# Tanh gate, written-out engine orders and held-back loads in a fused attention block on eight cores

## Chip, cores and metric

One Trainium2 chip, all 8 cores. Each core computes 256 of the 1024 query rows of one of two batches, on its own; there is no communication. The metric is the device time of one execution, in microseconds (us), of the slowest core. All data is float32 in HBM.

## What is computed

```python
x = attention(ln(x, ln1), ln(x, ln1), Wq1, Wkv1, Wo1, bo1) + x     # 16 heads of 16, 1024 keys
x = attention(ln(x, ln2), context, Wq2, Wkv2, Wo2, bo2) + x        # 77 keys
h = ln(x, ln3) @ Wff1 + bff1                                       # 256 -> 2048
lin, gelu = split(h, 2)
x = (lin * (gelu * sigmoid(1.702 * gelu))) @ Wff2 + bff2 + x       # geglu
# second layer: one more attention over the 77 context rows, one head of 256
x = rms_norm(softmax(Q K^T / 16) V @ Wfc^T + bfc + x, norm_w)
```

## The kernel before

Each core holds the whole batch's x (128 partitions x 8 tiles of 256) for the keys, its own two query tiles first. Work is cut into units with short names, each of which is filled by TensorE into a PSUM slot and drained by ScalarE or VectorE.

**Setup.** Statistics of x on VectorE (line 1007), the root on POOL (lines 343 and 344), the norms of two tiles of each half on VectorE (line 1000) and two on ScalarE (line 788). T1 transposes them, KP and QP are the key and query products, VP the values. `tops` bounds the scores from squared weights (`squares` on ScalarE, lines 798 to 800) and gives the scale `fit` and `unfit` on VectorE (lines 1041 to 1053). Keys are split in two float16 halves: khi (ScalarE, line 815) and klo (VectorE, line 1058). DMAs of 64 KB each copy rows of them into kst, a stacked form (line 275): the khi copies are issued by SP, but for one of each half of group 0, which ScalarE issues (line 829), the klo copies by POOL. The rest of kst holds a constant, which is set by VectorE (line 1228) for group 0 and by POOL in two parts (lines 352 and 359) for group 1.

**Steps.** Eight steps (two query tiles, four head groups), of four quarters each. S gives the scores by query (line 541) of a later step, whose maximum VectorE reduces (line 1088), POOL halves (lines 372 to 376) and QM adds to the queries. `transposed` (line 570) gives the scores by key, ScalarE takes the exponential (line 878), `weigh` (line 590) multiplies with the values, and TO turns the result for its division. The units of the second attention of query tile 0 (TA, O, ON, K2P, K2S, V2, T2, Q2P, Q2S, S2, QM2, ST2, PV2, TO2) and L1K are put between quarters of steps 4 to 7 (EXTRA).

**The end.** After `attended`, the same units of query tile 1 run between the feed-forward units of tile 0: FF (16 matmuls of 128x128, line 432) fills two banks, G (line 927) is the gate on ScalarE, H (line 1187) the product with the linear half on VectorE, and N (line 708) the matmuls with Wff2. T2 and T3 turn the normed rows. Then come the feed-forward units of tile 1 and the second layer (L1G, L1V, LS, LE, LT, LV, LQ, LN).

**What sets the order.** One list, SCHEDULE, is walked by TensorE, ScalarE and VectorE alike; only T1 of the second half is drained out of turn (DRAINED_FIRST, ahead of the first KP). Each engine runs its queue in order. A unit's PSUM slot is not chosen: it is the next in a ring of 4 slots in the setup, 2 in the steps and 3 at the end, and its filling waits until the unit that held the slot is drained:

```python
for u, slots in SCHEDULE:
    if slots:
        s = turn_of % slots
        turn_of = s + 1
        RING[u] = (s, held[s])
        held[s] += 1
```

`warm` (line 744) issues matmuls whose result nobody reads: 34 at the start, 1 to 3 ahead of seven units.

**Loads.** SP issues x in four parts with half of Wkv1 after the second, and at once behind them the other half of Wkv1, sel, ctxT, Wq2 and Wkv2 (lines 291 to 295). It then waits for khi, with the loads of rows and of the second layer between the copies of group 0 and of group 1.

## Time and profile before

| | us |
|---|---|
| runs | 164.57, 164.65, 164.99; median 164.65 |
| the profiled execution | 164.27 |
| its span, slowest core (core 1) | 161.4 |
| spans of the cores | 157.8 to 161.4 |
| TensorE matmul / weight load busy | 137.1 / 92.0 |
| VectorE / ScalarE / POOL busy | 89.1 / 86.8 / 30.5 |

The span runs from the first to the last instruction of a core; the execution's own time has 2.9 us more around it. A row of the timeline or the groups names its line in the kernel, the engine, the operation, and output<-input; in square brackets stands the idle time ahead of it and what ended that. DVE is VectorE, ACT ScalarE, PE TensorE's matmuls, PEld its weight loads, POOL GpSimd, SP the DMA queue's engine; a q behind a name is its sequencer. The granted clock is the share of 2.4 GHz that TensorE had, 0.50 being 1.2 GHz.

### The profile page before, as it was taken

The numbers are of one execution on the slowest core, as the hardware profiler recorded it, in microseconds if no ns is written. First come the engines' busy times: TensorE is split into PE (matmuls) and PEld (weight loads), VectorE is DVE, ScalarE is ACT, GpSimd is POOL, SyncE is SP. The second block draws the span as 40 slices with busy tenths as digits, with TensorE's granted clock in tenths as the row PEclk, the third lists the DMA queues.
The fourth block names the chain that finished last, engine by engine and source line by source line (L and its number), as shares of the span: only waits on it lengthen the run. The fifth ranks groups of instructions, "written<-read, shape, count | busy, mean of one in ns | idle before, by whom it ended". The sixth has DMA issues, their size and how long they took to land.

```text
span 161.4 us, 3895 instructions; the slowest of 8 cores (157.8 to 161.4 us)
## 1 busy us (share of the span) xinstructions
PE 137.1 (85%) x1542; PEld 92.0 (57%) x1542; DVE 89.1 (55%) x171; ACT 86.8 (54%) x163; POOL 30.5 (19%) x74
## 2 busy tenths in 40 slices
...
GB/s 109 200 262 254 3 67 131 161 289 144 105 285 326 226 4 6 0 4 0 4 0 4 0 4 0 4 0 4 0 2 4 0 0 6 0 0 0 0 0 65
DMA packets 8081, 10.79 MB, mean 67 GB/s; under 512 B 1152, under 2 KB 7168, under 8 KB 7808
## 3 DMA queue, kind: packets, MB, share of 16 engines
...
q0 software_dynamic: 256, 0.52, 1.5%
...
## 4 chain that ended last, share of the span: by engine, by line
PE 50%; DVE 15%; issue 11%; ACT 10%; DMA 6%; POOL 5%; SPq 1%; DVEq 0%; POOLq 0%; ACTq 0%
PE ps L432 29%; DMA x<-in_x 6%; DVE mm L1088 5%; PE ps L708 4%; PE ps L590 4%; ACT probs L878 4%; PE ps L541 3%; PE ps L570 2%; DVE tok L1000 2%; PE ps L608 1%; ACT qm L869 1%; PE ps L682 1%; PE ps L614 1%; DVE mm L1163 1%; POOL res L366 1%
## 5 line engine op out<-in xcount | busy, mean ns | idle before, releaser
L878 ACT ACTIVATE probs<-ps,unfit 128x512 f32<-128x512 f32 x64 | 40.4, 686 | 12.0 <-PE ps L570 11.8
L1088 DVE TENSOR_REDUCE mm<-ps 128x2 f32<-128x1024 f32 x32 | 38.8, 1221 | 13.0 <-PE ps L541 12.3
L590 PE MATMUL ps<-probs,v 128*32 128x128 f32 x512 | 20.4, 278 | 2.0 <-ACT outT L884 1.7
L432 PE MATMUL ps<-tok,wff 128*128 128x128 f32 x128 | 15.7, 277 | 0.0
L590 PEld LDWEIGHTS ps<-probs,v 128*32 128x32 f32 x512 | 12.2, 109 | 5.9 <-ACT probs L878 3.1
L744 PE MATMUL ps<-ones_b 128*128 128x512 bf16 x48 | 14.5, 452 | 1.2 <-POOL ones_b L333 1.2
L541 PE MATMUL ps<-kst,qst 64*128 64x512 f16 x64 | 12.8, 399 | 3.1 <-DVE mm L1088 1.0
L432 PEld LDWEIGHTS ps<-tok,wff 128*128 128x128 f32 x128 | 15.1, 192 | 0.5 <-issue 0.2
L570 PE MATMUL ps<-qm,kst 64*128 64x128 f16 x256 | 12.8, 220 | 0.4 <-ACT qm L869 0.4
L927 ACT ACTIVATE kst<-ps,cols 128x128 f32<-128x128 f32 x16 | 5.0, 363 | 13.6 <-PE ps L432 13.6
L570 PEld LDWEIGHTS ps<-qm,kst 64*128 64x128 f16 x256 | 8.5, 95 | 4.9 <-issue 2.0
L343 POOL TENSOR_SCALAR var<-mv 128x1 f32<-128x1 f32 (+1 forms) x6 | 1.1, 191 | 52.5 <-DVE mv L997 46.0
L372 POOL TENSOR_SCALAR mx_scaled<-mx 128x4 f32<-128x4 f32 x8 | 1.8, 221 | 45.2 <-DVE mx L1094 45.2
L1187 DVE SCALAR_TENSOR_TENSOR probs<-ps,cols,kst 128x128 f32<-128x128 f32 x16 | 4.9, 346 | 9.0 <-ACT kst L927 8.7
L744 PEld LDWEIGHTS ps<-ones_b 128*128 128x128 bf16 x48 | 5.3, 114 | 7.9 <-issue 4.2
L432 PE MATMUL ps<-wkv,xT 128*128 128x256 f32 x32 | 9.3, 442 | 0.0
L541 PEld LDWEIGHTS ps<-kst,qst 64*128 64x128 f16 x64 | 3.2, 93 | 10.6 <-issue 4.8
L432 PE MATMUL ps<-xT,wkv 128*128 128x512 f32 x16 | 7.9, 616 | 1.4 <-DVE klo L1058 0.8
L708 PE MATMUL ps<-wff,probs 128*128 128x256 f32 x32 | 8.5, 389 | 0.0
L432 PEld LDWEIGHTS ps<-wkv,xT 128*128 128x128 f32 x32 | 6.8, 223 | 1.6 <-issue 0.4
L432 PE MATMUL ps<-qhi,sel 128*128 128x128 f16 (+1 forms) x24 | 5.7, 261 | 1.5 <-POOL m_cols L376 1.0
L815 ACT ACTIVATE khi<-ps,fit 128x512 f16<-128x512 f32 x4 | 2.7, 687 | 6.3 <-PE ps L432 5.7
...
## 6 DMA issues: line engine op xcount, KB each, us to landing
...
x<-in_x SPq DMA_DIRECT2D x4, 256.0 KB, 6.8
...
kst<-khi SPq DMA_DIRECT2D x14, 64.0 KB, 3.2
...
wkv<-in_Wkv SPq DMA_DIRECT2D x2, 256.0 KB, 8.4
...
```

The lines of the kernel that those rows point to most:

```text
L432: mm_ = eng.matmul(out, lhs, rhs, start=(i == 0), stop=(i == len(terms) - 1))
L541: mm_ = eng.matmul(ps[:, bank(u, t), :], qst[r, p, P * i:P * i + P], kst[r, p, BLK * blk:BLK * blk + BLK], start=True, stop=True)
L570: mm_ = eng.matmul(ps[:, ST_BANKS[(n + t) % len(ST_BANKS)], P * kc:P * kc + P], kst[r, p, key:key + P], qm[r, k % 2, q, :], start=True, st ...
L590: mm_ = eng.matmul(ps[VPAD * h:VPAD * h + VPAD, PV, P * (k % 2):P * (k % 2) + P], v1[:, key, HG * G + h, :], probs[:, half, h, P * kc:P * ...
L708: mm_ = eng.matmul(ps[:, 6 + i, 0:D], hid[:, f, P * i:P * i + P], wff2[:, f, :], start=(f == 0), stop=(f == FC - 1))
L744: eng.matmul(ps[:, bank_, :], ones_b[:, :], ones_b[:, :].unsqueeze(1).to_broadcast([P, HALF, P]), start=True, stop=True)
L815: eng.activation(out, src, ACT.Copy, scale=fit[:, n:n + 1]).then_inc(hi_done, 1)
L878: eng.activation(probs[:, half, 2 * q + t, :], ps[:, ST_BANKS[n % len(ST_BANKS)], :], ACT.Exp, scale=unfit[:, 0:1]).then_inc(exp_done, 1)
L927: ins = eng.activation(gate[:, 2 * n + f, P * i:P * i + P], ps[:, bank(of, 1), P * f:P * f + P], ACT.Gelu_apprx_sigmoid, bias=cols[:, j:j ...
L1000: eng.tensor_scalar(dst, src, mv[:, i, 0:1], rstd[:, i:i + 1], ALU.subtract, ALU.mult).then_inc(done, 1)
L1088: eng.tensor_reduce(mm[:, k % 2, blk, q, :], ps[:, bank(u):bank(u) + 2, :], AX.X, ALU.max).then_inc(slot_of(u), 1)
L1187: ins = eng.scalar_tensor_tensor(out=hid[:, 2 * n + f, cut], in0=ps[:, bank(of), P * f:P * f + P], scalar=cols[:, j:j + 1], in1=gate[:, 2 ...
```

## The change

1. **The gate.** G computes tanh(0.851 (g + b)) in place of the sigmoid gate, waits for it, and halves it to (1 + tanh) / 2 with a Copy over both blocks, 128x256. H first multiplies by (g + b) on VectorE, waits, and then takes the product with the linear half. A small tile half_bias is filled on ScalarE at the start.
2. **Orders and slots.** SCHEDULE, EXTRA, AFTER and the ring are gone; in their place stand three lists, one for TensorE with the slot of each unit, one for ScalarE, one for VectorE.
3. **Loads and setup.** What follows x on SP's queue waits for its third part and comes in another order; the value half of Wkv2 has a semaphore of its own. All khi copies are issued by SP, those of both groups ahead of rows and the second layer's loads. kst is set by one memset on VectorE; m2_cols is set by POOL ahead of the first root. WARMING is 28.

```diff
-WARMING = 34
+WARMING = 28
...
-        SETUP = [("T1", 0, 0), ("T1", 0, 1), ("normed",), ("tops", 0), ("KP", 0, 0), ("T1", 1, 0), ("T1", 1, 1), ("QP",), ("KP", 0, 1), ("QS", 0), ("VP", 0)]
...
+        PE_PLAN = """
+            T1.0.0@0 T1.0.1@1 tops.0@2 KP.0.0@3 T1.1.0@0 T1.1.1@1 QP@2 KP.0.1@3 QS.0@0 VP.0@1 S.0.2@3 S.0.0@1 VP.1@0 S.0.1@1 S.0.3@2 KP.1.0@3 S.1.0@0
+            KP.1.1@1 QM.0@3 S.1.1@1 QS.1@0
+            step.0.0 S.1.2@1 S.1.3@0
+            step.0.1 VP.2@1 S.2.0@0 QM.1@1 S.2.1@1 tops.1@0
+            step.0.2 VP.3@1
+            step.0.3 S.2.2@0
+            step.1.0 S.2.3@0
+            step.1.1 S.3.0@0
+            step.1.2 S.3.1@1 QM.2@0
+            step.1.3 TO.0@0 S.3.2@1
...
+            step.4.3 S.6.2@1 TA.0.0@0
+            step.5.0 K2P@1 O.0.0@0 K2S@0 S.6.3@1
+            step.5.1 S.7.0@1
+            step.5.2 S.7.1@1 QM.6@0
+            step.5.3 TO.4@0 V2@1 T2.0@0 S.7.2@1 Q2P.0@0
...
+            attended TO.7@0 TA.1.0@2 T3.0@1 O.1.0@0 L1G@2 FF.0.0@0 T2.1@1 Q2P.1@2 N.0.0 Q2S.1.0@2 Q2S.1.1@0 S2.1.0@2 S2.1.1@0 FF.0.1@1 QM2.1.0@2
+            QM2.1.1@0 ST2.1.0@2 ST2.1.1@2 FF.0.2@0 PV2.1@2 TO2.1@2 N.0.1 TA.1.1@0 N.0.2 O.1.1@1 FF.0.3@2 T3.1@1 L1V@0 N.0.3 FF.1.0@2 FF.1.1@0 FF.1.2@1
+            T4.0@2 N.1.0 FF.1.3@0 LS.0@2 N.1.1 N.1.2 N.1.3 LT.0@0 T4.1@0 LS.1@1 LV.0@2 LT.1@0 LV.1@2"""
...
+        ACT_ORDER = plan("""
+            T1.0.0 T1.0.1 normed squares.1 KP.0.0 T1.1.0 T1.1.1 QP KP.0.1 QS.0 VP.0 VP.1 KP.1.0 KP.1.1 QM.0 QS.1
...
+            step.4.3 TA.0.0 K2P
+            step.5.0 K2S
+            step.5.1
+            step.5.2 QM.6 V2 T2.0
+            step.5.3 Q2P.0
...
+            attended TA.1.0 T3.0 G.0.0 T2.1 L1G Q2P.1 Q2S.1.0 Q2S.1.1 QM2.1.0 QM2.1.1 ST2.1.0 G.0.1 ST2.1.1 G.0.2 TA.1.1 G.0.3 T3.1 L1V G.1.0 G.1.1
...
+        DVE_ORDER = plan("""
+            T1.0.0 T1.0.1 tops.0 normed T1.1.0 KP.0.0 T1.1.1 QP KP.0.1 S.0.2 S.0.0 S.0.1 S.0.3 KP.1.0 S.1.0 KP.1.1
...
+            attended TO.7 ON.0.1 T3.0 TA.1.0 O.1.0 T2.1 H.0.0 Q2S.1.0 Q2P.1 Q2S.1.1 S2.1.0 S2.1.1 QM2.1.0 QM2.1.1 H.0.1 PV2.1 H.0.2 TO2.1 O.1.1
+            H.0.3 TA.1.1 T3.1 Y.0 H.1.0 H.1.1 H.1.2 H.1.3 LS.0 Y.1 LS.1 LV.0 LN.0 LV.1 LN.1""")
...
-            eng.dma_start(wkv1[:, :, D:2 * D], chunks(a["Wkv1"])[:, :, D:2 * D]).then_inc(w_in["wv1"], 16)
-            eng.dma_start(sel[:, :, :], a["sel"]).then_inc(w_in["sel"], 16)
+            eng.wait_ge(w_in["x2"], 16)
             eng.dma_start(ctxT[:, :, :], chunks(a["ctxT"])).then_inc(w_in["ctx"], 16)
             eng.dma_start(wq2[:, :, :], chunks(a["Wq2"])).then_inc(w_in["w2"], 16)
-            eng.dma_start(wkv2[:, :, :], chunks(a["Wkv2"])).then_inc(w_in["w2"], 16)
+            eng.dma_start(wkv2[:, :, 0:D], chunks(a["Wkv2"])[:, :, 0:D]).then_inc(w_in["w2"], 16)
+            eng.dma_start(sel[:, :, :], a["sel"]).then_inc(w_in["sel"], 16)
+            eng.dma_start(wkv1[:, :, D:2 * D], chunks(a["Wkv1"])[:, :, D:2 * D]).then_inc(w_in["wv1"], 16)
+            eng.dma_start(wkv2[:, :, D:2 * D], chunks(a["Wkv2"])[:, :, D:2 * D]).then_inc(w_in["wv2"], 16)
...
-                for t, r in HIGH_PLACES if o > 0 else HIGH_PLACES[:-1]:
+                for t, r in HIGH_PLACES:
...
-                if h == 1:
-                    alone(eng.memset(kst[:, HG:PAIRS, :].rearrange("p s n -> p (s n)").bitcast(F32)[:, 0:BLK * 2], M_ROWS))
...
-            alone(eng.memset(kst[:, HG:PAIRS, :].rearrange("p s n -> p (s n)").bitcast(F32)[:, BLK * 2:BLK * 4], M_ROWS))
...
+                    for c in range(NC):
+                        filled(eng, ("T1", 0, c))
                 eng.activation(ctx_sq[:, :, :], ctxT[:, :, :], ACT.Square)
...
-                if o == 0:
-                    eng.wait_ge(kst_set[0], 1)
-                    eng.wait_ge(hi_done, HIGHS.index(u) + 1)
-                    stack_rows(eng, khi, o, i, *HIGH_PLACES[-1])
...
                 for f in range(2):
-                    j = COL_FF + FC + 2 * n + f
-                    ins = eng.activation(gate[:, 2 * n + f, P * i:P * i + P], ps[:, bank(of, 1), P * f:P * f + P], ACT.Gelu_apprx_sigmoid, bias=cols[:, j:j + 1])
-                ins.then_inc(gate_done, 1)
+                    j = 2 * n + f
+                    ins = eng.activation(gate[:, j, P * i:P * i + P], ps[:, bank(of, 1), P * f:P * f + P], ACT.Tanh, scale=HALF_SLOPE, bias=half_bias[:, j:j + 1])
+                ins.then_inc(tanh_done, 1)
+                eng.wait_ge(tanh_done, m + 1)
+                both = gate[:, 2 * n:2 * n + 2, P * i:P * i + P]
+                eng.activation(both, both, ACT.Copy, scale=0.5, bias=0.5).then_inc(gate_done, 1)
...
+                cut = slice(P * i, P * i + P)
+                for f in range(2):
+                    j = COL_FF + FC + 2 * n + f
+                    ins = eng.scalar_tensor_tensor(out=gate[:, 2 * n + f, cut], in0=ps[:, bank(of, 1), P * f:P * f + P], scalar=cols[:, j:j + 1],
+                                                   in1=gate[:, 2 * n + f, cut], op0=ALU.add, op1=ALU.mult)
+                link(ins)
...
-            eng.memset(kst[:, 0:HG, :].rearrange("p s n -> p (s n)").bitcast(F32), M_ROWS).then_inc(kst_set[0], 1)
+            eng.memset(kst[:, :, :].rearrange("p s n -> p (s n)").bitcast(F32), M_ROWS).then_inc(kst_set, 1)
```

For comparison, the end of the order before, as TensorE walks it (slot behind @): `TO.7@1 TA.1.0@2 O.1.0@0 T3.0@1 L1G@2 FF.0.0@0 T2.1@1 Q2P.1@2 N.0.0 Q2S.1.0@0 Q2S.1.1@1 S2.1.0@2 S2.1.1@0 FF.0.1@1 QM2.1.0@2 QM2.1.1@0 ST2.1.0@1 ST2.1.1@2 FF.0.2@0 PV2.1@1 N.0.1 TO2.1@2 N.0.2 TA.1.1@0 O.1.1@1 FF.0.3@2 L1V@0 T3.1@1 N.0.3 FF.1.0@2`. ScalarE had G.0.1 ahead of QM2.1, and VectorE H.0.1 ahead of QM2.1.

## Rows read from the trace of the kernel before

**Rows 1.** Granted clock and span of two of the eight cores, and of a die.

```profile
core 1: 161.4 us, clock 0.977
...
core 6: 157.8 us, clock 0.994
...
die 1 (median of its cores): 160.3 us, clock 0.967
```

**Rows 2.** Core 1, two stretches; columns: busy time of each engine, granted clock, DMA.

```profile
35.00:38.00 3.00, 1.50 (x19) 0.81 (x19) 2.15 (x3) 2.29 (x6) 2.00 (x4) 0.98 0.76 168
38.00:44.50 6.50, 5.92 (x27) 3.70 (x26) 2.88 (x4) 3.48 (x5) 1.17 (x4) 0.50 0.61 126
```

**Rows 3.** Core 1, timeline, first (37.48) and steady-state (56.60) transposed scores.

```profile
37.48 0.40 PE L570 MATMUL ps<-qm,kst 64*128 64x128 f16 x8 [0.44 <-ACT qm L869]
...
56.60 0.40 PE L570 MATMUL ps<-qm,kst 64*128 64x128 f16 x8
```

**Rows 4.** Core 6, timeline, the same two instructions.

```profile
36.34 0.40 PE L570 MATMUL ps<-qm,kst 64*128 64x128 f16 x8 [0.44 <-ACT qm L869]
...
52.95 0.40 PE L570 MATMUL ps<-qm,kst 64*128 64x128 f16 x8
```

**Rows 5.** Core 1, timeline of the setup.

```profile
6.67 0.75 DVE L1007 BATCH_NORM_STATS2 st<-x 128x6 f32<-128x256 f32 x2 [1.85 <-DMA x<-in_x]
...
15.65 3.12 DVE L1000 TENSOR_SCALAR tok<-x,mv,rstd 128x256 f32<-128x256 f32 x2 [1.54 <-POOLq L358]
15.72 0.95 POOL L359 MEMSET kst<- 128x1024 f32 x1 [0.15 <-POOL shift L357]
...
20.77 0.69 ACT L815 ACTIVATE khi<-ps,fit 128x512 f16<-128x512 f32 x1 [0.58 <-DVE unfit L1053]
...
21.55 5.28 SPq L275 DMA_DIRECT2D kst<-khi  x6
...
22.30 1.98 PE L432 MATMUL ps<-xT,wkv 128*128 128x512 f32 x4 [0.75 <-DVE klo L1058]
...
30.14 0.80 PE L541 MATMUL ps<-kst,qst 64*128 64x512 f16 x4 [0.72 <-ACT v L849]
```

**Rows 6.** Core 1, loads of x, us from issue to landing.

```profile
DMA to landing us min/median/max: 3.3/6.8/9.5
```

**Rows 7.** Core 1, DMA issues; the last number is us from issue to landing.

```profile
kst<-khi SPq DMA_DIRECT2D x14, 64.0 KB, 3.2
...
wq<-in_Wq SPq DMA_DIRECT2D x1, 256.0 KB, 6.1
```

**Rows 8.** Core 1, timeline of ScalarE, exponentials of step 5.3.

```profile
86.73 1.26 ACT L878 ACTIVATE probs<-ps,unfit 128x512 f32<-128x512 f32 x2 [0.75 <-PE ps L570]
```

**Rows 9.** Core 1, groups of ScalarE by form; busy us, mean ns of one.

```profile
L927 ACT ACTIVATE kst<-ps,cols 128x128 f32<-128x128 f32 x16 | 5.0, 363 | 13.6 <-PE ps L432 13.6
...
L949 ACT ACTIVATE xs<-res,rms 128x256 f32<-128x256 f32 x1 | 0.5, 494 | 0.0
```

**Rows 10.** Core 1, a group of VectorE by form.

```profile
L1187 DVE SCALAR_TENSOR_TENSOR probs<-ps,cols,kst 128x128 f32<-128x128 f32 x16 | 4.9, 346 | 9.0 <-ACT kst L927 8.7 <-ACT tok L898 0.3
```

**Rows 11.** Core 1, timeline of the last stage.

```profile
111.49 0.41 DVE L1000 TENSOR_SCALAR tok_ln<-xs,mv,rstd 128x256 f32<-128x256 f32 x1 [0.15 <-DVE att L1100]
...
125.99 1.28 ACT L912 ACT_TABLE_LOAD   x1
...
127.28 2.11 ACT L912 ACTIVATE probs<-ps,unfit 77x1024 f32<-77x1024 f32 x2
...
129.65 1.08 PE L682 MATMUL ps<-probs,v 77*32 77x128 f32 x32 [0.22 <-ACT probs L912]
...
138.83 0.38 PE L627 MATMUL ps<-consts,tok_ln 128*128 128x128 f32 x2
```

**Rows 12.** Core 1, the chain that ended last; start, us, instructions.

```profile
134.12 4.33 PE ps L432 x26
...
140.10 3.61 PE ps L432 x32
```

More of the change, by code:

```diff
@@ L146, in build @@
         m2_set = sem("m2_set")
-        kst_set = [sem(f"kst_set{o}") for o in range(NC)]
+        kst_set = sem("kst_set")
         pool_done = sem("pool_done")
@@ L196, in build @@
-        EXTRA = {(0, 0): [("QS", 1)], (0, 1): [("VP", 2)], (0, 2): [("tops", 1)], (0, 3): [("VP", 3)],
[3 rows of a table removed]
-        OWN_FIRST = [(k, 2) for k in range(STEPS)] + [(GROUPS, 3)]
-        AFTER = [("TO", STEPS - 1), ("TA", 1, 0), ("ON", 0, 1), ("O", 1, 0), ("T3", 0), ("L1G",), ("FF", 0, 0), ("G", 0, 0), ("T2", 1), ("H", 0, 0), ("Q2P", 1), ("N", 0, 0),
-                 ("Q2S", 1, 0), ("Q2S", 1, 1), ("S2", 1, 0), ("S2", 1, 1), ("FF", 0, 1), ("G", 0, 1), ("H", 0, 1), ("QM2", 1, 0), ("QM2", 1, 1), ("ST2", 1, 0), ("ST2", 1, 1),
-                 ("FF", 0, 2), ("G", 0, 2), ("PV2", 1), ("N", 0, 1), ("H", 0, 2), ("TO2", 1), ("N", 0, 2), ("TA", 1, 1), ("O", 1, 1), ("FF", 0, 3), ("G", 0, 3), ("L1V",), ("H", 0, 3),
-                 ("T3", 1), ("N", 0, 3), ("Y", 0)]
@@ L214, in build, with plan @@
-        for k in range(STEPS):
-            for i in range(4):
-                SCHEDULE.append((("step", k, i), 0))
-                own, first = step_units(k)[i], int((k, i) in OWN_FIRST)
-                SCHEDULE += [(u, 0 if u[0] in UNRINGED else 2) for u in own[:first] + EXTRA.get((k, i), []) + own[first:]]
-        SCHEDULE += [(("attended",), 0)] + [(u, 0 if u[0] in UNRINGED else 3) for u in AFTER]
+        def plan(text):
+            return [(w[0],) + tuple(int(n) for n in w[1:]) for w in (u.split("@")[0].split(".") for u in text.split())]
```

149 lines of the change are left out of this document (104 added, 45 removed), and 3 rows, old and new, of the table EXTRA.

## The prediction, made before the changed kernel was run

> **What bounds the kernel now.** I read the cores first. The slowest core sets the time, and it is not slow everywhere: core 1 spans 161.4 us, core 6 spans 157.8 us, with granted clocks of 0.977 and 0.994 [rows 1]. The windows show where: on core 1 TensorE is busy for 1.50 of 3.00 us at full clock, and from then to 44.5 us it is granted 0.50, the 1.2 GHz level, while it is busy almost all the time [rows 2]. The same two instructions on both cores price this: core 6 is ahead by 1.14 us at the first transposed scores and by 3.65 us in the steady state [rows 3, 4]. So the low clock costs core 1 2.51 us, and 1.14 us of the spread comes from the landing of its inputs.
>
> Then the setup [rows 5]. The statistics wait for the last x tiles, whose load takes 9.5 us from issue to landing [rows 6]. The two VectorE norms of the second half take 3.12 us, beside two memsets on POOL; the same form, of the same size, takes 0.41 us where POOL is idle [rows 11]. The scale (tops) follows on VectorE from 18.77, khi comes at 20.77, the next key product at 22.30, and the scores of the second key half at 30.14, when the 64 KB copies into kst have landed.
>
> Between 57 and 107 us every engine takes part in each step and TensorE rarely waits. In the last stage the chain is nearly all TensorE: 26 matmuls in 4.33 us and 32 in 3.61 us, each without a pause [rows 12]. The table loads there lie in ScalarE's waiting time.
>
> **The setup, part by part.**
> (a) The kst memset moves whole to VectorE, 1.8 to about 3.5 us, from 1.23 to 4.75. The first pair of statistics, 0.75 us, then ends at 5.5; the second pair starts at 6.67, after 1.85 us in which VectorE waited for x [rows 5], and that wait hides it. On a core whose x lands earlier it costs up to 5.5 - 4.82 = 0.7 us. POOL's memset of m2_cols goes in front, where POOL waits for statistics. Nothing is left beside the norms: 3.12 us become 2 x 0.41 = 0.82, so 2.3 us go from that place; the first norms gain 0.6 us the same way.
> (b) The loads behind x are held until x2 has landed. Bounds: the last x load gains nothing, or 2.7 us (if its 9.5 us shrink to the median of 6.8 [rows 6]). I take 1.1 us, for a second half that is ready at 14.5 in place of 15.65.
> (c) tops runs on VectorE before these norms, in time that was idle, and takes its 2.0 us off the path behind them. New order by hand: tops done 15.0, norms done 15.9.
> (d) ScalarE now squares the second weights ahead of khi: three activations, two of 128x512 like khi's 0.69 us [rows 5] and a small one that overlaps them: 1.4 us, paid on the path. It waits for loads that start once x2 has landed, by my estimate at 9.2 (2.2 + about 7); the third is issued at 10.2, and with 6.1 us to land [rows 7] it is there at 16.3, in place of 15.6 when ScalarE is free. khi: 16.3 + 1.4 = 17.7 at worst, 17.0 at best, against 20.77. What comes next is the xT half behind klo on VectorE: 19.3; so the next key product starts at 19.4 to 19.9, against 22.30.
> (e) All eight khi copies of group 0 are now issued by SP, 5.28 / 6 = 0.88 us each [rows 5]. ScalarE had two of them. The last is issued 3.5 us after the second khi (22.0), so at about 24.6 to 25; with 3.2 us to land [rows 7], the scores go on at 27.7 to 28.2, against 30.14. The rows and L1 loads move behind the copies of group 1; POOL needs rows first after its second maximum, at about 40, and may wait to 44, but it has no maximum to deliver until 49. Hidden.
> (f) Slots: the first QM no longer waits for a score reduction, but QS.1 now precedes the first step, and QM.1 and S.2.1 share slot 1, about 1.0 us of pauses on TensorE. Followed through steps 0 and 1, 2.4 us of the gain reach the steady state. Bounds 1.5 and 3.
> Six fewer warming matmuls end before the first transposes can start, at 10.4: nothing.
> (g) Clock. The pause at 16 to 19 us goes, and the stretch of [rows 2] is filled by QS.1. I take it that no core falls to 1.2 GHz there: 2.5 us on core 1. Bounds 0 and 2.5. An engine that falls elsewhere is a rival.
>
> **The steps.** Slots and order are the same from 2.0 to 4.2. In 4.3 ScalarE takes K2P before the exponentials of 5.0, and in 5.2 V2 before those of 5.3: it waits for a product that TensorE makes after that step's scores. The exponentials of 5.3 began at 86.73 [rows 8]; by hand they begin at 89.0. Against it Q2P, which moved up, is out of the way of step 6. What is late next is the QM of step 7, by 0.75 us, and TO.5 then fills a pause. Sum: 0.4 us lost; bounds -0.3 and 1.5.
>
> **The last stage.** The gate was 2 x 0.31 us on ScalarE; tanh costs the same if its form does, plus a wait and a halving over 128x256 from SBUF, nearest row 0.49 us [rows 9]: 1.17 us in all. The multiply adds a pair and a wait on VectorE: two of 0.346 us that overlap to 0.61 become 1.27 us [rows 10]. TensorE needs 1.8 us for each FF unit [rows 12], so neither engine bounds a stream of them: 8 x 0.55 and 8 x 0.66 us lie beside it. They cost where a unit lies between two links of the cross attention:
> - T2.1 drains behind the halving: 0.5 us later, of which 0.4 reach Q2S.
> - ST2.0 and ST2.1 of tile 1 share slot 2, and G.0.1 sits between them: PV2.1 starts at 130.25, against 129.65 [rows 11].
> - H.0.2, 1.27 us, is ahead of the division of TO2.1, and O.1.1 starts at 135.35, against 134.12 [rows 12]. T3.1 moves from 138.83 to 139.65.
> - L1V (1.54 us of the 4.33) stood in front of T3.1 and filled the wait for its norm; now it follows. TensorE waits 1.1 us ahead of T3.1, and FF.1.0 starts at 142.3, against 140.1.
> After FF.1.0 the products are the same; N.1.3 waits 0.1 us for the longer gate. Sum: 2.3 us lost; bounds 0.5 (half of the delays covered) and 3.5.
> Table loads: before has four around the gate, 1.28 us each; no row of before has a tanh, so they may go or stay. The sum above takes them as gone from one place only, the exponential of ST2.0, which was held to 127.28; the others were covered. If they stay, that is rival 4.
> By the Trainium skill (ScalarE: Activation LUTs, "Table sets: the hidden batching unit") tanh lies in the set of exp, so all four would go. The same page ("What ACT_TABLE_LOAD costs") adds a drain of about 1.38 us to the load; the sum would be up to 1.4 us better by it. The trace disagrees: the load at 125.99 ends at 127.27, and the exponential starts at 127.28 [rows 11].
>
> **Sum.** -2.4 - 2.5 + 0.4 + 2.3 = -2.2 us. The profiled execution took 164.27 us, its span 161.4; the median is 164.65, 0.4 above it. I forecast 164.65 - 2.2 = 162.4 us.
>
> **Rivals.**
> 1. The setup gains, but some core still falls to 1.2 GHz early on. For it: one such core is enough, and the median clock of die 1 is 0.967, lower than core 1's [rows 1], so core 1 is not alone. Against: both thin stretches are filled. 162.4 + 2.5 = 164.9 us, between no change and a little slower or faster. 0.18.
> 2. The held-back loads are late. The place is ScalarE, in order: squares.1 waits, and khi, xT, QP and KP.0.1 are queued behind it. From a landing at 20.77 - 1.4 = 19.4 us on, the setup gains nothing; that is 9.2 us for the third load, where x3 took up to 9.5. The thin stretches stay, and the losses of steps and end remain: 164.65 + 2.7 = 167.4 us. Against: the load has little beside it. 0.10.
> 3. The clock falls in the last stage, where I see pauses of 0.85, 0.8 and 1.1 us between 131 and 140. 7 us at half rate cost 3.4: 165.8 us. Against: the products between them are dense. 0.06.
> 4. The change doesn't do what it says: tanh brings its own loads. Two then stand in the link ST2.0, G, ST2.1: 162.4 + 2.6 = 165.0 us. 0.06.
> 5. The losses at the end are covered by what I have not seen: 162.4 - 1.8 = 160.6 us. 0.15, taken as a part of the forecast.
>
> **Numbers.** The forecast with its lighter form has 0.60. The range, 160.0 to 165.2 us, holds it and rivals 1 and 4 (0.84 in all, less their edges). About 0.3% can be told from no change, 0.5 us. Faster: 0.57 of the forecast, a third of rival 1, 0.64. Same: most of the rest of rival 1, 0.14. Slower: rivals 2, 3, most of 4, and losses at their bounds, 0.22.
>
> **What would show it.** Right: second norms of 0.4 us each; khi near 17.5, the next key product before 20, the second key half at 28; no stretch at 0.50 before 50 us on the slowest core; one table load in all; ScalarE waiting for K2P and V2 in step 5; TensorE waiting 1 us ahead of T3.1. Wrong: squares.1 waiting for a DMA past 19 us, a clock of 0.50 on any core before 50 us, or the stage from the first FF to the last N no longer than before.

## The result: slower, and the profile after

The changed kernel took 165.64 us in the median of 10 runs, the kernel before 164.23 us in 10 runs beside it. The ratio is 1.011, with a 95% interval of 1.007 to 1.016: slower, by about 1%. The forecast was 162.4 us, in a range that ended at 165.2.

The cores of the profiled execution (165.72 us), to be held against [rows 1]:

```profile
core 5: 163.7 us, clock 0.970
core 6: 158.3 us, clock 0.998
```

The setup of the slowest core, 5, in its timeline. It answers to [rows 5]:

```profile
1.65 3.47 DVE L1304 MEMSET kst<- 128x4096 f32 x1 [1.65 <-PEq L1368]
...
14.55 0.73 DVE L1071 TENSOR_SCALAR tok<-x,mv,rstd 128x256 f32<-128x256 f32 x2
...
17.00 0.33 ACT L868 ACTIVATE ctx_sq<-ctxT 128x154 bf16<-128x154 f32 x1 [1.69 <-DMA wkv<-in_Wkv]
...
18.28 0.67 ACT L885 ACTIVATE khi<-ps,fit 128x512 f16<-128x512 f32 x1
...
20.60 3.65 PE L501 MATMUL ps<-xT,wkv 128*128 128x512 f32 x4 [2.56 <-DVE xT L1104]
```

The second norms took 0.73 us in place of 3.12. But ScalarE waited 1.69 us for the held-back half of Wkv2 before it could square it, so khi came at 18.28, and the next key product took 3.65 us. The windows of this core say why (columns as in [rows 2]); the granted clock there is the 1.2 GHz level for most of the stretch:

```profile
20.50:24.50 4.00, 3.90 (x8) 1.70 (x9) 0.61 (x1) 0.22 (x1) 1.14 (x2) 0.57 0.31 88
```

Core 6 had neither delay. Its squares found the weights there, and the same product took 1.95 us:

```profile
13.98 0.32 ACT L868 ACTIVATE ctx_sq<-ctxT 128x154 bf16<-128x154 f32 x1
...
15.24 0.67 ACT L885 ACTIVATE khi<-ps,fit 128x512 f16<-128x512 f32 x1
...
17.56 1.95 PE L501 MATMUL ps<-xT,wkv 128*128 128x512 f32 x4 [0.56 <-DVE xT L1104]
...
19.55 0.69 ACT L885 ACTIVATE khi<-ps,fit 128x512 f16<-128x512 f32 x1 [1.82 <-PE ps L501]
```

In the steps, ScalarE's queue on core 6: K2P and V2 stand ahead of exponentials and wait 1.60 and 1.64 us for TensorE, as the change put them. [Rows 8] is the start of the exponentials of 5.3 on core 1 before.

```profile
73.29 0.39 ACT L885 ACTIVATE k2hi<-ps,fit 128x154 f16<-128x154 f32 x1 [1.60 <-PE ps L501]
73.58 1.26 ACT L944 ACTIVATE probs<-ps,unfit 128x512 f32<-128x512 f32 x2
...
81.67 0.38 ACT L919 ACTIVATE v<-ps 77x256 f32<-77x256 f32 x1 [1.64 <-PE ps L501]
...
81.95 1.25 ACT L944 ACTIVATE probs<-ps,unfit 128x512 f32<-128x512 f32 x2
```

In the last stage, core 6 again: G.0.3 with its Copy, H.0.3 with its two products, T3.1 that waits 0.94 us for its norm, L1V (134.24) behind it, and FF.1.0 at 136.75. The two that answer to [rows 11, 12] are T3.1 and FF.1.0:

```profile
132.63 0.62 ACT L994 ACTIVATE kst<-ps,half_bias 128x128 f32<-128x128 f32 x2 [3.13 <-PE ps L501]
...
133.29 0.42 ACT L998 ACTIVATE kst<-kst 128x256 f32<-128x256 f32 x1
133.84 0.60 DVE L1258 SCALAR_TENSOR_TENSOR kst<-ps,cols,kst 128x128 f32<-128x128 f32 x2
...
133.97 0.44 PE L697 MATMUL ps<-consts,tok_ln 128*128 128x128 f32 x2 [0.94 <-DVE tok_ln L1071]
...
134.24 1.03 PE L501 MATMUL ps<-wfcT,kvT 128*77 128x256 f32 x4
...
134.47 0.61 DVE L1263 SCALAR_TENSOR_TENSOR probs<-ps,cols,kst 128x128 f32<-128x128 f32 x2
...
136.75 3.51 PE L501 MATMUL ps<-tok,wff 128*128 128x128 f32 x30
```

The groups by form on core 5, against [rows 9, 10]: tanh costs what the sigmoid gate cost, the Copy 0.42 us, the added product as much as the old one, and there is one table load in the whole kernel:

```profile
L994 ACT ACTIVATE kst<-ps,half_bias 128x128 f32<-128x128 f32 x16 | 5.0, 362 | 12.7 <-PE ps L501 12.7
...
L998 ACT ACTIVATE kst<-kst 128x256 f32<-128x256 f32 x8 | 3.3, 416 | 0.3
...
L1258 DVE SCALAR_TENSOR_TENSOR kst<-ps,cols,kst 128x128 f32<-128x128 f32 x16 | 4.9, 345 | 7.8 <-ACT kst L998 7.2 <-ACT tok L964 0.6
...
L1033 ACT ACT_TABLE_LOAD x1 | 1.3, 1283 | 2.2 <-POOL m_cols L407 2.2
```

Core 6 ran at full clock in both profiled executions, so its stages can be set side by side. Each is the time between the starts of two ScalarE instructions; "k.q" is the first exponential of step k, quarter q, and the last column is the slowest core of each, core 1 before and core 5 after (us):

| from, to | core 6 before | core 6 after | difference | slowest, difference |
|---|---|---|---|---|
| start, 2.0 | 54.66 | 50.84 | -3.82 | -2.70 |
| 2.0, 4.0 | 13.43 | 13.67 | +0.24 | +0.24 |
| 4.0, last outT copy | 38.42 | 39.72 | +1.30 | +1.31 |
| last outT copy, G.0.0 | 6.75 | 6.78 | +0.03 | +0.04 |
| G.0.0, G.0.3 | 20.18 | 21.62 | +1.44 | +1.44 |
| G.0.3, G.1.0 | 4.91 | 6.10 | +1.19 | +1.20 |
| G.1.0, G.1.3 | 7.31 | 6.44 | -0.87 | -0.86 |
| G.1.3, end | 12.12 | 13.16 | +1.04 | +1.60 |
| span | 157.78 | 158.34 | +0.56 | +2.26 |

From 4.0 on, a stage took the same to 0.1 us on all cores of a run that kept their clock, so these rows are the measure of the experiments below. The profiled executions of end_gate_as_before, setup_change_only, old_gate_new_end and warm_end were slow ones of their kernels, so they are read by stage only, and the ratios come from the other executions.

The first two rows need more care. Up to 2.0 the cores of one execution lie up to 5 us apart, as their loads land at different times and some fall to the lower clock. Between 2.0 and 4.0 all cores took 13.4 us in the kernel before, but in the changed kernel core 0 took 14.17 and core 2 13.80. On core 0 TensorE stood still for 0.43 us in the middle of a unit of step 2 and waited for nothing that the profile shows:

```profile
60.70 0.60 PE L660 MATMUL ps<-probs,v 128*32 128x128 f32 x10 [0.43 <-issue]
```

In other kernels with the new setup the same pause was 1.26 us and its core then fell to 1.2 GHz: so core 6 of setup_change_only took 16.5 us for this stage, and core 2 of squares_late 16.4. None of the three kernels with the old setup shows it. Its cause is open.

The forecast's three sums, for the slowest core, were -4.9, +0.4 and +2.3; measured are -2.7, +1.6 and +3.4.

### The profile page after: what moved, and what is told of

Read it like the earlier page. It is cut to its first block, busy times and chain, and to the rows that moved or that the text cites. A ratio compares the mean times of both kernels' runs of the same rounds, so it can differ in the third digit from the quotient of the medians.

```text
span 163.7 us, 3900 instructions; the slowest of 8 cores (158.3 to 163.7 us)
## 1 busy us (share of the span) xinstructions
PE 135.5 (83%) x1536; PEld 90.5 (55%) x1536; DVE 92.5 (57%) x187; ACT 84.2 (51%) x168; POOL 28.6 (18%) x72
## 4 chain that ended last, share of the span: by engine, by line
PE 50%; DVE 16%; ACT 11%; DMA 10%; issue 6%; SPq 2%; POOL 2%; DVEq 0%; POOLq 0%; ACTq 0%
PE ps L501 28%; DVE mm L1159 7%; DMA x<-in_x 5%; PE ps L660 5%; PE ps L778 4%; ACT probs L944 4%; DMA wkv<-in_Wkv 4%; PE ps L611 3%; PE ps L640 2%; DMA kst<-khi 2%; PE ps L678 1%; PE ps L752 1%; ACT probs L978 1%; ACT khi L885 1%; DVE tok_ln L1071 1%
## 5 line engine op out<-in xcount | busy, mean ns | idle before, releaser
L814 PE MATMUL ps<-ones_b 128*128 128x512 bf16 x42 | 13.4, 465 | 1.4 <-POOL ones_b L405 1.2
L501 PE MATMUL ps<-xT,wkv 128*128 128x512 f32 x16 | 9.6, 729 | 3.2 <-DVE xT L1104 3.2
L994 ACT ACTIVATE kst<-ps,half_bias 128x128 f32<-128x128 f32 x16 | 5.0, 362 | 12.7 <-PE ps L501 12.7
L640 PEld LDWEIGHTS ps<-qm,kst 64*128 64x128 f16 x256 | 8.0, 94 | 4.8 <-issue 1.7
L1258 DVE SCALAR_TENSOR_TENSOR kst<-ps,cols,kst 128x128 f32<-128x128 f32 x16 | 4.9, 345 | 7.8 <-ACT kst L998 7.2
L814 PEld LDWEIGHTS ps<-ones_b 128*128 128x128 bf16 x42 | 4.8, 116 | 7.1 <-issue 3.7
L501 PE MATMUL ps<-wkv,xT 128*128 128x256 f32 x32 | 7.9, 389 | 0.0
L1129 DVE SCALAR_TENSOR_TENSOR klo<-ps,fit,khi 128x512 f16<-128x512 f32 x4 | 3.0, 751 | 8.3 <-ACT khi L885 8.3
L501 PEld LDWEIGHTS ps<-xT,wkv 128*128 128x128 f32 x16 | 3.2, 222 | 6.7 <-issue 3.8
## 6 DMA issues: line engine op xcount, KB each, us to landing
wff<-in_Wff SPq DMA_DIRECT2D x1, 1024.0 KB, 15.1
```

The costliest lines, as they stand in the source:

```text
L501: mm_ = eng.matmul(out, lhs, rhs, start=(i == 0), stop=(i == len(terms) - 1))
L640: mm_ = eng.matmul(ps[:, ST_BANKS[(n + t) % len(ST_BANKS)], P * kc:P * kc + P], kst[r, p, key:key + P], qm[r, k % 2, q, :], start=True, st ...
L814: eng.matmul(ps[:, bank_, :], ones_b[:, :], ones_b[:, :].unsqueeze(1).to_broadcast([P, HALF, P]), start=True, stop=True)
L994: ins = eng.activation(gate[:, j, P * i:P * i + P], ps[:, bank(of, 1), P * f:P * f + P], ACT.Tanh, scale=HALF_SLOPE, bias=half_bias[:, j:j ...
L1129: eng.scalar_tensor_tensor(out=out, in0=src, scalar=fit[:, n:n + 1], in1=hi, op0=ALU.mult, op1=ALU.subtract).then_inc(slot_of(u), 1)
L1258: ins = eng.scalar_tensor_tensor(out=gate[:, 2 * n + f, cut], in0=ps[:, bank(of, 1), P * f:P * f + P], scalar=cols[:, j:j + 1], in1=gate[: ...
```

## Experiments

A ratio is to the kernel before, with its 95% interval; the changed kernel is 1.011. "Last stage" is from the last outT copy to the end on a core at full clock: 51.3 us before, 54.1 us in the changed kernel. The parts add (setup_change_only), and the experiments on the setup start from that kernel.

### The gate

**gate_only.** The kernel before, with the changed G and H:

```diff
-                    ins = eng.activation(gate[...], ps[...], ACT.Gelu_apprx_sigmoid, bias=cols[:, j:j + 1])
+                    ins = eng.activation(gate[...], ps[...], ACT.Tanh, scale=HALF_SLOPE, bias=half_bias[:, j:j + 1])
...
+                eng.activation(both, both, ACT.Copy, scale=0.5, bias=0.5).then_inc(gate_done, 1)
```

> The kernel before with only the gate of the change (tanh, Copy, second product on VectorE); orders, slots, loads and setup are those of before. In the changed kernel the full-clock core 6 needed 54.1 us from its last outT copy to its end, against 51.3 before. Theory A, the longer gate is on the path of the feed-forward units: 1.5 to 2.5 us more in the last stage, ratio to the kernel before 1.009 to 1.015, and none in the setup or the steps. Theory B, the table loads that go (1.28 us each) pay for the longer gate and the last stage lost by its order and slots: ratio 0.997 to 1.003. Theory C, what was lost is the clock that falls near the end on other cores: this kernel keeps before's clock and its ratio is 1.000, with TensorE at the full clock to the end.

Measured: 1.038 (1.034 to 1.042), far above all three theories. At full clock (core 0) the last stage is 55.7 us, 4.4 longer. By stage that is 1.7 from G.0.0 to G.0.3, 0.6 to G.1.0, 1.1 to G.1.3 and 1.0 to the end. On two cores (1 and 4) TensorE fell to the lower clock between G.0.0 and G.0.2 and lost 1.6 us there, and on seven of eight it fell near the end, with 14.2 to 15.7 us from G.1.3 to the end in place of 13.2. Core 1, two windows (busy time, granted clock):

```profile
124.00:128.00 4.00, 2.48 (x23) 0.76 0.00 0
...
158.00:162.00 4.00, 4.00 (x11) 0.50 0.00 0
```

**tanh_only.** As gate_only, without Copy and second product, so the gate is a bare tanh:

```diff
-                    ins = eng.activation(..., ACT.Gelu_apprx_sigmoid, bias=cols[:, j:j + 1])
+                    ins = eng.activation(..., ACT.Tanh, scale=0.851, bias=cols[:, j:j + 1])
```

> The kernel before with the tanh in place of the sigmoid gate, and neither the Copy nor the second product: it leaves out the half, the one and the factor g + b, so the gate is a bare tanh. The tanh gate in full cost 3.8% in this order. Theory A, the cost is the chain of added instructions, and the function itself is no dearer: the four table loads of 1.28 us go, of which 0 to 1.3 us lay on the path, ratio 0.991 to 1.001. Theory B, the function or its place in the order is the cost: ratio above 1.010.

Measured: 1.000 (0.995 to 1.005), theory A, with a last stage of 51.0 us at full clock. So the function costs nothing, and the four table loads that go give back 0.3 us. All of the 4.4 us of gate_only, and 0.3 more, are the two added instructions and what waits behind them.

How they reach the path is seen in two kernels that differ in the gate alone (both below). First with the old gate, core 0, in the timeline of the stretch behind PV2.1:

```profile
124.04 1.08 PE L752 MATMUL ps<-probs,v 77*32 77x128 f32 x32 [0.22 <-ACT probs L978]
...
125.10 0.63 ACT L993 ACTIVATE kst<-ps,cols 128x128 f32<-128x128 f32 x2
...
125.82 0.61 DVE L1253 SCALAR_TENSOR_TENSOR probs<-ps,cols,kst 128x128 f32<-128x128 f32 x2
...
126.58 1.10 PE L778 MATMUL ps<-wff,probs 128*128 128x256 f32 x4
126.68 0.26 DVE L1165 RECIPROCAL rec<-ps 128x16 f32<-128x16 f32 x1 [0.24 <-PE ps L760]
...
127.54 0.41 PE L684 MATMUL ps<-consts,att 128*128 128x128 f32 x2
```

Then with the tanh gate:

```profile
125.46 1.08 PE L752 MATMUL ps<-probs,v 77*32 77x128 f32 x32
125.57 0.63 ACT L994 ACTIVATE kst<-ps,half_bias 128x128 f32<-128x128 f32 x2 [0.74 <-PE ps L501]
126.23 0.42 ACT L998 ACTIVATE kst<-kst 128x256 f32<-128x256 f32 x1
...
127.22 0.60 DVE L1258 SCALAR_TENSOR_TENSOR kst<-ps,cols,kst 128x128 f32<-128x128 f32 x2
...
127.86 0.61 DVE L1263 SCALAR_TENSOR_TENSOR probs<-ps,cols,kst 128x128 f32<-128x128 f32 x2
...
128.61 0.26 DVE L1170 RECIPROCAL rec<-ps 128x16 f32<-128x16 f32 x1
128.61 1.10 PE L778 MATMUL ps<-wff,probs 128*128 128x256 f32 x4 [0.54 <-DVE probs L1263]
...
129.55 0.38 PE L684 MATMUL ps<-consts,att 128*128 128x128 f32 x2
```

The old H.0.2 ends 2.4 us after the start of PV2.1, the new one 3.0 us after it. N.0.2 on TensorE waits 0.54 us for it, the RECIPROCAL of TO2.1's division is queued behind it on VectorE, and TA.1.1 starts 4.09 us after PV2.1 in place of 3.50. The other links between cross attention and gate are put together alike, though only this one is followed here. In tile 1 a slot is free only when H is done: G.1.0 to G.1.3 takes 8.4 us for 7.3.

**no_copy** and **no_product** take one of the two out of the changed kernel, with its new order:

```diff
-                eng.activation(both, both, ACT.Copy, scale=0.5, bias=0.5).then_inc(gate_done, 1)
```

> The changed kernel without the Copy that halves the tanh on ScalarE (the gate's values are then tanh instead of the half of one plus tanh). Theory A, every instruction of the gate's chain is on the path in the last gates of tile 0, in tile 1 and behind the last one: 1.0 to 2.0 us come back, ratio 0.999 to 1.005. Theory B, ScalarE has room and TensorE is the bound: under 0.4 us, ratio 1.009 to 1.011.

```diff
-                    ins = eng.scalar_tensor_tensor(out=gate[...], in0=ps[...], scalar=cols[:, j:j + 1], in1=gate[...], op0=ALU.add, op1=ALU.mult)
-                link(ins)
```

> The changed kernel without the second product on VectorE, so the gate lacks its factor g + b. Theory A, as for the Copy, and more since other VectorE work queues behind it (the divisions of PV2.1 and TO2.1, the norm ahead of T3.1): 1.5 to 3.0 us come back, ratio 0.993 to 1.002. Theory B, hidden behind TensorE: under 0.4 us, ratio 1.009 to 1.011.

Measured: no_copy 1.015 (1.011 to 1.020), no_product 1.007 (1.004 to 1.011). By the time alone both are near the changed kernel, within its interval. By the trace, the last stage is 53.7 and 53.4 us at full clock, 0.4 and 0.7 less than 54.1. So neither theory A's size holds: in the new order taking out one of the two gives little back. The 2.8 us that gate and order cost together are not taken apart further, as no run has the new order with a bare tanh.

### Order and slots of the last stage

**end_as_before** puts the last stage's lists and slots of before into the changed kernel; **end_gate_as_before** the old gate as well. Of TensorE's list:

```diff
-            attended TO.7@0 TA.1.0@2 T3.0@1 O.1.0@0 ...
-            QM2.1.1@0 ST2.1.0@2 ST2.1.1@2 FF.0.2@0 PV2.1@2 TO2.1@2 N.0.1 ... FF.0.3@2 T3.1@1 L1V@0 N.0.3 FF.1.0@2 FF.1.1@0 FF.1.2@1
+            attended TO.7@1 TA.1.0@2 O.1.0@0 T3.0@1 ...
+            QM2.1.1@0 ST2.1.0@1 ST2.1.1@2 FF.0.2@0 PV2.1@1 N.0.1 TO2.1@2 ... FF.0.3@2 L1V@0 T3.1@1 N.0.3 FF.1.0@2 FF.1.1@0 N.1.0
```

> The changed kernel with the orders and slots of the last stage as before; tanh gate kept. Theory A, the gate itself makes the last stage longer: at most 0.8 us comes back, ratio 1.006 to 1.011. Theory B, the new order and slots made it longer (norm ahead of T3.1 late, ST2 in one slot, PV2 late): 1.5 to 2.5 us comes back, ratio 0.996 to 1.002.

> The changed kernel with both the last stage's orders and slots and the gate as before (the table loads come back). Whatever the share of gate and order, the whole last stage is then that of before: 2.5 to 3 us less than the changed kernel on a full-clock core, ratio 0.992 to 0.996. Rival, the loss is the clock near the end, which follows from an earlier start of the work and not from the units: the ratio stays above 1.004. The difference to the run with the last stage's orders alone is the price of the gate: 1.5 to 2.5 us by theory A, under 0.5 us by theory B.

Measured: 1.029 (1.024 to 1.033) and 0.998 (0.995 to 1.002). Both theories on the first are wrong in sign: with the tanh gate the new order is better by 1.7%, and with the old order the tanh gate costs 3.0%, about 4.9 us, where 1.5 to 2.5 were expected at most. At full clock the last stage is 55.8 and 51.4 us, so 4.4 us of it are there without any fall of the clock. The second kernel's ratio lies just above its expected range (0.996) and well below its rival's (1.004), and its last stage is that of before to 0.1 us.

**old_gate_new_end** keeps the new order with the old gate, and has steps 4.3 to 7.3 as before:

```diff
-            attended TA.1.0 T3.0 G.0.0 ... QM2.1.0 QM2.1.1 ST2.1.0 G.0.1 ST2.1.1 G.0.2 ...
+            attended TA.1.0 T3.0 G.0.0 ... QM2.1.0 QM2.1.1 G.0.1 ST2.1.0 ST2.1.1 G.0.2 ...
```

> The last stage's new order and slots with the gate of before (G.0.1 ahead of ST2.1.0, so that the table loads are as many as before), steps 4.3 to 7.3 as before. With the tanh gate the new order gained 2.9 us over the old one. Theory A, it is the better order whatever the gate: 1.5 to 3 us faster than the kernel with the setup change only, ratio 0.970 to 0.982. Theory B, it was made for the tanh gate and only makes room for its longer chain: equal to the kernel with the setup change only within 0.8 us, ratio 0.984 to 0.994.

Measured: 1.017 (1.011 to 1.023), against 0.988 with the old order: worse by 2.9%, which neither theory had. Core 1 shows a place of it:

```profile
119.52 1.28 ACT L978 ACT_TABLE_LOAD   x1
...
120.81 1.11 ACT L978 ACTIVATE probs<-ps,unfit 77x1024 f32<-77x1024 f32 x1
...
121.97 0.42 PE L741 MATMUL ps<-q2m,k2st 64*77 64x128 f16 x8 [2.43 <-ACT probs L978]
...
122.32 3.33 PE L501 MATMUL ps<-tok,wff 128*128 128x128 f32 x16
```

ST2.0 and ST2.1 of tile 1 share a slot, so TensorE waits 2.43 us for the first exponential, which waits for a gate and a table load. Behind this wait FF.0.2 took 3.33 us, where it takes 2.05 in end_as_before; the clock granted from 122 to 128 us was 0.72. Six of eight cores lost 1.6 us or more between G.0.0 and G.0.3 in this way; the two that kept their clock there (5 and 7) took 22.0 us, for 20.2 with the old order. With each stage taken from cores at full clock the last stage is 54.4 us, 3.1 more than with the old order. I moved G.0.1 in this kernel, so what the order alone costs with the old gate is not separated from that move.

### The steps

**mid_as_before**: the changed kernel with the lists and slots of steps 4.3 to 7.3 of before.

```diff
-            step.5.0 K2P@1 O.0.0@0 K2S@0 S.6.3@1
-            step.5.1 S.7.0@1
+            step.5.0 K2P@1 O.0.0@0 S.6.3@1
+            step.5.1 K2S@0 S.7.0@1
...
-            step.4.3 TA.0.0 K2P
-            step.5.0 K2S
+            step.4.3 TA.0.0
+            step.5.0 K2P
+            step.5.1 K2S
```

> The changed kernel with the orders and slots of steps 4.3 to 7.3 as before on all three engines (K2P, K2S, V2, Q2P, TO, Q2S back in their places). Theory A, the K2P and V2 drains ahead of ScalarE's exponentials cost the stretch from the exponentials of step 4.0 to the last outT copy some 1.6 to 2.0 us on a full-clock core: this goes, ratio to the kernel before 0.998 to 1.002 instead of 1.011. Theory B, this stretch is bound by TensorE and the pause only moved: under 0.5 us comes back, ratio 1.008 to 1.011.

Measured: 1.002 (0.998 to 1.005). From 4.0 to the last outT copy it takes 38.4 us, as before: theory A in the ratio, though only 1.3 us came back.

**k2p_later** moves only K2P on ScalarE (the lower half of that diff, but for K2S); **k2p_k2s_later** K2P and K2S, on TensorE too (all of it, but nothing of V2, Q2P and the later steps).

> The changed kernel with one move: ScalarE drains K2P behind the exponentials of step 5.0 and not ahead of them. With all orders of steps 4.3 to 7.3 as before the stretch from the exponentials of 4.0 to the last outT copy was 1.3 us shorter. Theory A, the drain ahead of the exponentials, which waits 1.6 us for TensorE, is the cause: all or most comes back, ratio 1.001 to 1.005. Theory B, TensorE's own order does it too, since K2S stands there ahead of S.6.3 and waits for the drain: under 0.4 us or slower than the changed kernel, ratio 1.008 to 1.016.

> The changed kernel with K2P drained on ScalarE behind the exponentials of 5.0 and K2S moved to step 5.1 on TensorE and ScalarE. Moving K2P alone took 2.0 us off the stretch up to the exponentials of 5.0 and put them back by those of 5.3. Theory A, K2S ahead of S.6.3 held TensorE, so that the wait moved there: now 1.0 to 1.5 us come back by the last outT copy, ratio 1.001 to 1.006. Theory B, V2 ahead of the exponentials of 5.3 or what follows takes it: under 0.4 us comes back, ratio 1.009 to 1.014.

Measured: 1.012 (1.008 to 1.017) and 1.013 (1.010 to 1.016). With K2P alone moved, the stretch stays at 39.7 us: 7.1 us from 4.0 to 5.0 as before, but 10.3 from 5.0 to 5.3 where the changed kernel needs 8.4 and before 7.9: theory B. K2S stands ahead of S.6.3 on TensorE, and ScalarE waits for it (core 1, K2S drained at 76.40):

```profile
74.24 0.39 ACT L885 ACTIVATE k2hi<-ps,fit 128x154 f16<-128x154 f32 x1 [0.38 <-PE ps L501]
...
76.40 0.78 ACT L905 ACTIVATE k2st<-ps,consts 128x616 f16<-128x616 f32 x1 [1.78 <-PE ps L501]
...
77.07 1.26 ACT L944 ACTIVATE probs<-ps,unfit 128x512 f32<-128x512 f32 x2
```

With K2S moved too the stretch takes 39.1 us: 0.6 of the 1.3 us are back, between the two theories. The rest must lie in what this kernel leaves as changed, V2 and what follows it; the ACTIVATE of V2 still waits 1.64 us for TensorE, but no run moves V2 alone. The measured time doesn't show the 0.6 us, which is within the intervals.

### The setup

**setup_change_only**: the changed kernel with gate, steps 4.3 to 7.3 and last stage of before, all three of the edits above together.

> The changed kernel with the gate, the orders and slots of steps 4.3 to 7.3 and those of the last stage as before: what is left of the change is its setup, its loads and the small moves in steps 0 to 4. Theory A (the parts add): 0.9984 of the kernel with the last stage as before, times 1.0016 over 1.0111 for the steps: ratio 0.989 (0.985 to 0.993), some 1.8 us faster than before, and faster than both kernels. Rival, one limit stands behind all parts (the granted clock falls by what was gained): ratio 0.996 to 1.001.

Measured: 0.988 (0.985 to 0.992), 161.21 us in the median: theory A, which had 0.989. The parts add, and this kernel beats both.

**squares_late**, from there:

```diff
-            T1.0.0 T1.0.1 normed squares.1 KP.0.0 T1.1.0 T1.1.1 QP KP.0.1 QS.0 VP.0 VP.1
+            T1.0.0 T1.0.1 normed KP.0.0 T1.1.0 T1.1.1 QP KP.0.1 QS.0 VP.0 squares.1 VP.1
```

> The kernel with the setup change only (ratio 0.988), and in it squares.1 on ScalarE behind the drain of VP.0 instead of ahead of the first khi. In the changed kernel six of eight cores waited there 0.24 to 1.69 us for the held-back half of Wkv2, and all spent 1.3 us on the squares. Theory A, this delay stands on the path of the setup: first khi 1.3 us earlier on a core that did not wait and up to 3.0 us on one that did, first exponential 1.0 to 2.5 us earlier, ratio 0.974 to 0.984. Theory B, the setup is bound behind it by TensorE and by the stacked keys: first khi earlier, first exponential within 0.4 us of before the move, ratio 0.985 to 0.991.

Measured: 0.973 (0.969 to 0.977), 159.05 us in the median, the fastest kernel here. The first khi comes at 14.0 to 15.4 us on the eight cores, where it came at 15.2 to 18.7 in setup_change_only, and the median of the first exponentials is 34.0 against 36.2. That is theory A, at the upper end of what it gave.

**loads_at_once**, from setup_change_only:

```diff
-            eng.wait_ge(w_in["x2"], 16)
             eng.dma_start(ctxT[:, :, :], chunks(a["ctxT"])).then_inc(w_in["ctx"], 16)
```

> The kernel with the setup change only, and in it what follows x on SP's queue no longer waits for the third part of x. Theory A, the held-back loads made room for x: without the wait the second half of x is ready 0.5 to 1.2 us later, and with it the second norms and the first exponential; on cores where the squares waited for Wkv2 this is made good; ratio 0.988 to 0.998. Theory B, the wait costs more than it gives, since the squares on ScalarE wait for the late Wkv2: first exponential earlier on the late cores by 0.5 to 1.5 us, ratio 0.980 to 0.986.

Measured: 0.980 (0.976 to 0.985), theory B. The median of the start of the second norms on ScalarE goes from 14.4 to 14.7 us. So the held-back loads made room for x by 0.3 us at most, and as the cores of one execution lie up to 2.0 us apart here, even that isn't shown. But no core's squares waited, and the latest first exponential came at 36.2 us, against 37.4.

**kst_on_pool** and **pool_memsets_back**, from setup_change_only: kst set as before, and then also m2_cols:

```diff
+                if h == 1:
+                    alone(eng.memset(kst[:, HG:PAIRS, :]...[:, 0:BLK * 2], M_ROWS))
...
+            alone(eng.memset(kst[:, HG:PAIRS, :]...[:, BLK * 2:BLK * 4], M_ROWS))
+            eng.sem_inc(kst_set[1], 1)
+            alone(eng.memset(m2_cols[:, :, :, :], 0.0))
```

> The kernel with the setup change only, and in it kst is set as before: group 0 by VectorE, group 1 by POOL in two parts, one of them beside the second norms on VectorE. Theory A, of the prediction: the norms beside the POOL memset take 3.1 us instead of 0.8 us, all of it on the path: first khi 2 to 2.3 us later, ratio 0.999 to 1.004. Theory B, the norms lengthen but the squares or TensorE are late anyway: under 0.8 us, ratio 0.988 to 0.993.

> The kernel with the setup change only, with kst set as before and the memset of m2_cols on POOL behind it, beside the second norms, as before. With the kst memsets alone the second norms took 1.24 us against 0.73 and the ratio was 0.984. Theory A, the longer of the two, m2_cols (1.80 us), is what stretches the norms to 3.1 us: norms at 2.9 to 3.3 us, first exponential 1.5 to 2.2 us later than with kst alone, ratio 0.994 to 1.002. Theory B, the norms lengthen but the squares behind them wait for Wkv2 in any case: first exponential under 0.8 us later, ratio 0.983 to 0.990.

Measured: 0.984 (0.978 to 0.989), so the kst memsets cost nothing that can be told (theory B or better), and 0.993 (0.989 to 0.997) with m2_cols as well (near theory A). The second norms of kst_on_pool (core 2) and of pool_memsets_back (core 0, with POOL's two memsets):

```profile
14.39 1.24 DVE L1070 TENSOR_SCALAR tok<-x,mv,rstd 128x256 f32<-128x256 f32 x2
```

```profile
15.17 2.88 DVE L1070 TENSOR_SCALAR tok<-x,mv,rstd 128x256 f32<-128x256 f32 x2
```

```profile
15.00 0.95 POOL L431 MEMSET kst<- 128x1024 f32 x1 [0.15 <-POOL shift L429]
16.11 1.80 POOL L433 MEMSET m_cols<- 128x2048 f16 x1 [0.15 <-POOL kst L431]
```

The pair takes 0.73 us alone, 1.24 beside one memset of 0.95 us and 2.88 beside two; the memsets of the last kernel end at 17.91 and the norms at 18.05. The longer one, m2_cols, makes most of it. First exponential: 36.2, 36.6 and 38.1 us in the medians of the three kernels. By the Trainium skill (SBUF — State Buffer, "Who interferes with whom") VectorE and POOL share a pair of ports, and when VectorE is in a two-port mode, whichever of them issues first holds the pair for its whole instruction, while the other is blocked. The rows fit this, as the norms end 0.14 us behind the second memset; no row tells the mode of the norms.

### The clock near the end

**warm_end**: the changed kernel with more matmuls that nobody reads.

```diff
-        WARM = {... ("T3", 1): 2, ("LT", 1): 2, ("LV", 1): 1}
+        WARM = {... ("T3", 1): 2, ("T4", 1): 3, ("LS", 1): 3, ("LT", 1): 2, ("LV", 1): 1}
```

> The changed kernel with three matmuls whose result nobody reads ahead of T4.1 and three ahead of LS.1, where TensorE waits for VectorE and ScalarE near the end. In the changed kernel five of eight cores fell to 1.2 GHz behind these waits and needed 13.7 to 14.5 us from the last gate to the end instead of 13.2. Theory A, the fall comes from the waits: no core falls, 13.2 to 13.5 us on all, ratio 1.005 to 1.009. Theory B, it falls however busy TensorE is: the falls stay, and the added matmuls cost 0.3 to 0.8 us more, ratio 1.012 to 1.016.

Measured: 1.015 (1.010 to 1.019), the ratio of theory B, but the trace speaks for the mechanism of theory A. From G.1.3 to the end all eight cores took 13.6 to 13.7 us, where the changed kernel took 13.2 on three cores and 13.7 to 14.5 on five. These are single executions: in the three other kernels with this last stage (mid_as_before, k2p_later, k2p_k2s_later) two, four and one core took over 13.3 us. The windows show it, core 2 of the changed kernel and core 0 of this one (busy time, granted clock):

```profile
152.00:154.00 2.00, 2.00 (x9) 0.69 0.00 0
154.00:156.00 2.00, 2.00 (x5) 0.50 0.00 0
```

```profile
152.00:154.00 2.00, 1.64 (x9) 1.00 0.03 8
154.00:156.00 2.00, 2.00 (x13) 1.00 0.00 0
```

The added matmuls cost 0.5 us on a core that had not fallen, and the measured time shows no gain.

## Why the prediction was wrong, by its steps

**(a) Memsets and norms.** Right in the cause, and the second norms took 0.73 us for the 0.82 forecast. What made them slow before was m2_cols more than kst.

**(b), (c) Loads and tops.** The second half of x was ready 1.3 us earlier (13.8 for 15.1, median of the cores) where I took 1.1, but the held-back loads account for 0.3 of it at most. tops left the path: khi followed the squares at once.

**(d) The squares.** Priced about right: 1.3 us for the 1.4 forecast, where the weights were there. I let them be ready at 16.3 at worst; six of eight cores waited 0.24 to 1.69 us, to 17.0 on core 5, with khi at 18.28 for the 17.7 at worst. squares_late shows that 1.5% of the time could be had by another place for them; I did not ask where else the squares could stand.

**(e), (f) Copies, slots.** On core 6 the gain up to 2.0 was 3.8 us, above the upper bound of 3; on the median core 3.2.

**(g) The clock: the step that failed first.** I had no core fall, worth 2.5 us. The fall of [rows 2], which took 2.5 us on three cores before, is gone. But two cores, 0 and 5, fell earlier, in the key product behind a wait of TensorE (2.06 and 2.56 us): 5.9 and 6.0 us from first to second khi, for 4.3 on the others. The late Wkv2 had lengthened this wait: without the hold (loads_at_once) it was 0.7 to 0.8 us on the cores 1, 3 and 6, and no core fell there. It doesn't always cost the clock, as core 3 of setup_change_only kept it behind 2.36 us. The slowest core thus gained 2.7 us up to 2.0 where I had 4.9. This is rival 1, by another wait than the one I looked at, and joined to rival 2, the late loads, which I had as all or nothing.

**The steps: mis-sized.** The delay itself was right: 89.0 - 86.73 = 2.3 us forecast up to the exponentials of 5.3, 2.4 measured on core 6 (from 4.0: 15.0 before, 17.4 after). I had 1.9 us of it come back, mostly through Q2P, which moved up; 1.1 came back. Measured cost: 1.3 us, plus 0.2 between 2.0 and 4.0, where I had called slots and order the same; what costs those 0.2 us stays open.

**The last stage: right in the sum, wrong in the cause.** 2.3 us forecast, 2.8 to 2.9 measured at full clock. I had the gate's instructions lie mostly beside other work, and the new order cost most of the sum (L1V behind T3.1, ST2 in one slot). T3.1 waited 0.94 us for the 1.1 forecast, and FF.1.0 followed T3.1 by 2.8 us for 1.1 before, as forecast. But the gate in the old order costs 4.4 us at full clock, and the new order takes 1.7 us of it back, all of it from G.1.0 to G.1.3, where three feed-forward units of tile 1 stand in a row in three slots: 6.4 us for 8.4. I never priced the gate in the old order, so the order looked like a loss.

**Clock at the end, rival 3 in kind.** I gave it 0.06 and saw it in another place: five cores fell behind the waits from 150 us on, at a price of 0.6 to 1.4 us and not 3.4. (Before, one core of eight fell there too, core 7, for 1.2 us.) Of the 4.5 us between the forecast's -2.2 and the slowest core's +2.3, 2.2 are the setup (clock and the wait for Wkv2), 1.2 the steps, 0.5 to 0.6 the last stage at full clock and as much the clock at the end. Rival 4 did not happen: there is one table load. That the four would go was right; they had lain almost wholly in waiting time, as tanh_only gained only 0.3 us.
